# GpSimd waits between the four groups of eight row scatters in both routed feed-forward blocks

### What is the reference?

```python
def _L0_ffn_ref(hidden_states, ...):            # E = 16 experts of width 176, TOP_K = 4, shared width 704
    shared = _silu_and_mul(x @ shared_gate_up_w.T) @ shared_down_w.T
    shared = shared * jax.nn.sigmoid(x @ sgate_w.T)
    routing_weights = jax.nn.softmax(x @ gate_w.T, axis=-1)
    topk_w, topk_ids = jax.lax.top_k(routing_weights, TOP_K)
    for e in experts:
        coef = jnp.sum(jnp.where(topk_ids == e, topk_w, 0.0), axis=-1)
        acc = acc + (_silu_and_mul(x @ w13[e].T) @ w2[e].T) * coef[:, None]
    return shared + acc

x = x + 0.5 * _L0_ffn_ref(_layernorm(x), ...)
x = x + _L0_attn_ref(_layernorm(x), ...)
x = x + 0.5 * _L0_ffn_ref(_layernorm(x), ...)
```

### Which lines change?

`pool` waits, before the scatters of slot kinds 2, 1 and 0, until all eight of the kind just before have landed. `s_scat[k]` gains 16 as each scatter of kind k lands, so the count waited for is 128 in the first block and 256 in the second. The order and number of the scatters stay, and nothing else is changed.

```diff
@@ -695,6 +695,8 @@
                 if f:
                     pool.wait_ge(s_laid, 16 * NE)
                 for k in reversed(range(TOPK)):
+                    if k < TOPK - 1:
+                        pool.wait_ge(s_scat[k + 1], 16 * TT * (f + 1))
                     for t in range(TT):
                         nc.gpsimd.indirect_dma_start(
                             xg_dram, bass.IndirectOffsetOnAxis(ap=slot[:, t, k:k + 1], axis=0),
```

### What does the profiler show before the change?

How to read it: one execution, slowest core, us unless ns; L and a number is a source line. 1 busy time by engine, 2 the same in 40 slices (tenths; PEclk the granted TensorE clock), 3 DMA queues, 4 the chain that set the end, 5 groups by cost and what they waited for, 6 DMA issues and landing times.

```text
span 693.2 us, 14570 instructions
## 1 busy us (share of the span) xinstructions
PE 562.6 (81%) x4310; PEld 301.5 (43%) x4310; DVE 511.9 (74%) x1521; ACT 404.4 (58%) x830; POOL 243.7 (35%) x201
## 2 busy tenths in 40 slices
PE   3896407899890388999998999999979997999960
PEld 2363204677570143333322322333425654777740
DVE  6789805797683967888899888887737574888864
ACT  5477505776460358766674777677776333676630
POOL 3388301778884200000000000000012773887780
PEclk9999758999995589999999999999999997999985
DMA  5388739887677109732222201222200334888868
GB/s 176 99 263 247 245 117 314 155 141 137 104 100 173 54 26 308 223 112 78 81 74 77 78 16 63 78 78 78 78 1 17 114 128 118 150 148 147 137 71 258
DMA packets 78299, 87.71 MB, mean 127 GB/s; under 512 B 5905, under 2 KB 72337, under 8 KB 78226
## 3 DMA queue, kind: packets, MB, share of 16 engines
q1 hardware_dynamic: 55104, 54.93, 26.0%
q0 software_dynamic: 16608, 21.77, 18.7%
q10 hardware_dynamic: 6514, 10.10, 5.1%
HBM read 33.15 MB, written 53.62 MB: 125 GB/s over the span
## 4 chain that ended last, share of the span: by engine, by line
PE 43%; POOL 15%; DMA 13%; issue 12%; DVE 9%; ACT 5%; SPq 3%; DVEq 0%; POOLq 0%; ACTq 0%
POOL xg_dram L699 10%; PE psum L1566 10%; PE psum L1536 9%; DMA acc_dram<-R,add_to 9%; PE psum L1321 7%; PE psum L1549 5%; POOL acc_dram L710 4%; PE psum L1532 3%; PE psum L1553 2%; DVE m_part L1272 2%; DMA R<-acc_dram 2%; SPq L572 1%; ACT kT L859 1%; PE psum L1369 1%; DMA xg_dram<-R,o_tok 1%
## 5 line engine op out<-in xcount | busy, mean ns | idle before, releaser
L1272 DVE TENSOR_REDUCE m_part<-psum 128x1 f32<-128x512 f32 (+3 forms) x304 | 182.4, 657 | 30.7 <-PE psum L1536 29.3
L710 POOL DMA_INDIRECT acc_dram<-R,add_to x94 | 147.7, 1571 | 87.0 <-DVE R L1130 63.5
L885 ACT ACTIVATE R<-psum 128x1024 f32<-128x1024 f32 x144 | 141.0, 1022 | 43.5 <-PE psum L1549 33.3
L1321 PE MATMUL psum<-W_ex,R 128*128 x564 | 104.8, 324 | 3.2 <-ACT R L799 3.0
L726 POOL TENSOR_TENSOR R<-R 128x256 f16<-128x256 f32 x6 | 3.9, 667 | 279.8 <-ACT R L867 279.8
L1536 PE MATMUL psum<-kT,qTs 128*128 128x512 f16 (+3 forms) x384 | 98.6, 330 | 1.9 <-DVE m_part L1272 1.2
L699 POOL DMA_INDIRECT xg_dram<-R,o_tok x64 | 73.0, 1141 | 47.2 <-DVE o_tok L1024 28.3
L1566 PE MATMUL psum<-R,vals 128*32 128x512 f32 x576 | 76.7, 604 | 0.4 <-ACT oT L893 0.2
L799 ACT ACTIVATE R<-psum 128x512 f16<-128x512 f16 x94 | 54.5, 581 | 28.8 <-PE psum L1369 28.8
L1321 PE MATMUL psum<-xT,W_sh 128*128 128x512 f16 x264 | 64.0, 395 | 6.6 <-DVE R L1080 3.7
L1321 PEld LDWEIGHTS psum<-W_ex,R 128*128 128x128 f16 x564 | 52.4, 100 | 26.8 <-issue 5.3
(11 more groups left out here) (196 smaller groups left out, 966.9 us busy)
## 6 DMA issues: line engine op xcount, KB each, us to landing
xg_dram<-pad_sb SPq DMA_DIRECT2D x16, 1296.0 KB, 7.1
R<-xg_dram SPq DMA_DIRECT2D x88, 144.0 KB, 2.5
kT<-w_dram ACTq DMA_DIRECT2D x15, 512.0 KB, 3.9
R<-acc_dram SPq DMA_DIRECT2D x24, 256.0 KB, 5.6
acc_dram<-rot_b SPq DMA_DIRECT2D x3, 1152.0 KB, 7.8
acc_dram<-ex SPq DMA_DIRECT2D x6, 576.0 KB, 3.5
xg_dram<-pad_sb SPq DMA_DIRECT2D x17, 144.0 KB, 1.8
kT<-w_dram SPq DMA_DIRECT2D x4, 384.0 KB, 6.2
```

The lines of the kernel that those rows point to most:

```text
L710: nc.gpsimd.indirect_dma_start(acc_dram[f][n % NA], bass.IndirectOffsetOnAxis(ap=add_to[:, n % 8:n % 8 + 1], axis=0), y_sb[:, n % 4, :], N ...
L885: nc.scalar.activation(prob[:, n % 2, 2 * pair:2 * pair + 2, :].rearrange("p g n -> p (g n)"), psum[:, 1024 * pair:1024 * (pair + 1)], ACT ...
L1272: nc.vector.tensor_reduce(m_part[:, h:h + heads, kt // 4], ps, axis=AX.X, op=ALU.max).then_inc(free_of(e), 1)
L1321: ins = nc.tensor.matmul(o, stat(a, k), mov(b, k), start=first and n == 0, stop=last and n == 3 * k_parts - 1, **kw)
```

### What were the times without the change?

| what | before |
|---|---|
| median of 3 runs | 692.03 us (691.96 to 697.31) |
| the profiled execution's own time | 695.08 us |
| its span | 693.2 us |
| granted TensorE clock, mean | 0.923 of full speed |
| busy: PE / DVE / ACT / POOL | 562.6 / 511.9 / 404.4 / 243.7 us |
| scatters (L699, both blocks) | 64, 73.0 us busy |
| first block's scatters | first starts at 26.95 us, last at 75.36 us |
| second block's scatters | first starts at 533.92 us, last at 575.48 us |

### What happened to the run time?

New time over old: 1.0216, so slower.

| | before | after |
|---|---|---|
| median | 695.22 us (10 runs, 689.40 to 698.08) | 709.90 us (10 runs, 706.33 to 714.93) |
| ratio | | 1.0216, 95% interval 1.0175 to 1.0257 |
| profiled execution, span | 693.2 us | 711.2 us |
| granted TensorE clock, mean | 0.923 | 0.900 |
| first block: first scatter's start to last landing | 52.16 us | 62.64 us |

What follows compares the result with a forecast made beforehand. The prediction took GpSimd's row of scatters to bound the kernel where the change acts. Three waits per block add about 12 us to 692.0 us, making 704 us; less half a microsecond, 703.5 us, range 697.5 to 710 us.

Steps and rivals of the forecast that it cites:

- the direction: Whole kernel: slower by over 1%, chance 0.80; within 1% 0.17, faster by over 1% 0.03.
- the first block's price: At the first block's three boundaries, a 3.75 us landing makes each wait cost 2.7 us: 8 us for three.
- The drain, and not the wait, costs: At each of three boundaries per block, GpSimd loses the landing less 1.26 us, plus some tenths for the semaphore.
- 0.2 us for the wake: At each boundary in both blocks, some tenths are added for the semaphore, estimated at 0.2 us.
- No slack behind the scatters: Both blocks: TensorE idles 16.0 us and 3.9 us for the scatters' ends, so delay passes on by the same time.
- The sum: Both blocks' waits: 8 us in the first, 4 to 6.5 us in the second, taken as about 12 us.
- Half a microsecond taken off for full queues: First block: some scatters are stretched by full queues and may go faster after a pause, so half a microsecond less.
- The base: Whole kernel before the change: 692.0 us, to which the forecast added about 12 us.
- The low clock: Start of attention, experiments' rival: change acts mainly through TensorE's clock staying low longer, 8 us; no chance given.

### Why the direction was right and the first block's price was too low

**Main cause.** The kernel became 15 us slower (ratio 1.0216, interval 1.0175 to 1.0257) because GpSimd, whose row of 32 scatters is on the path to the end in both feed-forward blocks, now stands idle three times in each for its eighth scatter to land. With the waits in the first block alone the ratio was 1.0136, with those in the second alone 1.0062. In the traces with full weight loads, the time from the first block's first scatter to its last landing was 50.9 to 52.2 us where no wait there let all scatters land, and 61.6 to 62.6 us where three did, about 10.6 us more; in the second block it was 43.9 to 44.0 us and 48.0 to 48.3 us, about 4.2 us more. Together that is 14.8 us, beside a loss of 15 us that the interval leaves between 12 and 18 us.

**The drain, and not the wait, costs: right.** A drain is a wait until every scatter issued so far has landed. The forecast priced each as the landing of the last scatter before it, less the 1.26 us pitch at which scatters otherwise follow each other, plus 0.2 us for the wake, the time from the landing to the start of the next scatter. With each wait set one kind back, so that eight scatters were still on their way, the time stayed (693.50 us, ratio 0.9994) and GpSimd was never idle for a landing. In the second block the landing at a boundary was 2.42 to 2.56 us, the next scatter started 0.45 us behind it (562.99 to 563.44 us), and the drain cost 1.6 us: 5.0 us for three, while the scatters' own busy time fell by 1.0 us (33.09 to 32.12 us), so that first start to last landing grew by 4.0 us. The forecast said 4 to 6.5 us. Seven drains in place of three cost 11.3 us there, again 1.6 us each on the mean. The 0.2 us for the wake was an estimate without a row; in the changed kernel it was 0.45 us in this example and 0.26 to 0.27 us at the three boundaries of the first block.

The Trainium skill, "DMA: Bandwidth & Descriptors", section "Anatomy of one DMA — SWDGE (gpsimd) path", puts about 2.0 us of fixed cost on such a DMA, and most of it on the wait for the write's confirmation before the semaphore may rise. The traces agree in size: 2.42 to 2.56 us for 147 KB at the second block's boundaries, where no weight loads ran. That is a time that scatters in a row hide behind each other and a drain lays open.

**No slack behind the scatters: right, to about a microsecond.** The forecast said that a later last scatter moves the rest of the block by as much. From the last landing of the first block to the start of attention it took 157.0 to 159.6 us in all eight traces, whether the landing was at 77.2 or at 98.0 us. TensorE's longest wait for the first sorted tile grew from 16.0 to 26.9 us. In the second block from the last landing to the end it took 111.9 to 115.3 us without drains and 110.9 to 113.2 us with them; a microsecond or so may be given back there, which the spread does not settle. TensorE's wait for the fourth tile grew from 3.9 to 6.4 us.

**The price in the first block: this step failed by size.** The forecast took its landing from the last scatter of all, 3.75 us, and made 2.7 us of each drain, 8 us for three. At the three boundaries the landings took 5.20, 5.16 and 4.25 us, GpSimd was idle 4.40, 4.47 and 3.56 us, and they cost 4.10, 4.17 and 3.26 us over the usual 0.30 us: 11.5 us. The last landing, now without a neighbour, took 2.44 us and gave 1.3 us back. That leaves 10.2 us, with the 0.2 us by which the scatters' own time grew 10.5 us. The last scatter was the wrong sample: in the kernel before it was issued at 75.36 us, where the expert weight loads come thinly (one was issued at 72.38 and the next at 77.75 us), and the boundaries of the changed kernel fall at 36 to 73 us, where ScalarE issued 16 such loads in 41 us (30.32 to 71.06 us). The same view that gave the median landing of 3.2 us gave a longest one of 6.7 us, which warned that 3.75 us was no upper bound. With the weight loads cut to 64 KB each GpSimd's idle time at the same boundaries was 1.89, 1.75 and 1.88 us, and the three waits made the first block 3.4 us longer in place of 10.5 us. So the loads beside the scatters are the cause of the dearer drain.

The same page of the Trainium skill, section "Issuing engines are not separate DMA queues", says that DMAs of different issuing engines end up on the same 16 DMA engines and interleave. The two runs with small loads agree with it: the waits belong to GpSimd's queue and their price was set by ScalarE's.

**The sum: carried on at its low end.** The forecast's own terms, 8 us in the first block and 4 to 6.5 us in the second, give 12 to 14.5 us; it went on with 12. The second block's 4 us then came out, but in part by luck: the idle time alone was 5.0 us, and the 1.0 us by which the scatters there went faster was in no term for that block.

**Half a microsecond taken off for full queues: not borne out.** The forecast held that stretched scatters of the first block (the longest 3.59 us where 0.96 us is usual) come from full queues and shrink after a pause. In the changed kernel the busy time of the first block's scatters did not shrink (39.95 us before, 40.18 us after), and two of the stretched ones, 2.85 us at 41.77 us and 2.03 us at 59.70 us, were the first behind a drain, when no scatter was on its way. Nor are other transfers the reason for the longest: with small weight loads, where the DMA share fell from 0.90 to 0.39 between 40 and 50 us and from 0.85 to 0.37 between 50 and 60 us, the same 3.59 us scatter stood at the same place. In the kernel before, the timelines of GpSimd and then of VectorE show what ran then:

```profile
58.10 1.05 POOL L699 DMA_INDIRECT xg_dram<-R,o_tok  x1 [0.30 <-issue]
59.45 3.59 POOL L699 DMA_INDIRECT xg_dram<-R,o_tok  x1 [0.30 <-issue]
...
58.23 2.50 DVE L1069 SCALAR_TENSOR_TENSOR W_ex<-kT,W_ex 128x192 f16<-128x192 f32 x9
60.64 0.69 DVE L1086 TENSOR_TENSOR R<-R 128x512 f16<-128x512 f32 x1
61.24 0.96 DVE L1045 TENSOR_TENSOR oT<-qTs 128x768 f32<-128x768 f32 x1
```

VectorE had a run of operations with two inputs in SBUF (the on-chip memory), nine weight conversions and two more behind them, up to 62.2 us. The Trainium skill, "GPSIMD Engine Reference", section "Key points", says that GpSimd shares its SBUF interfaces with VectorE and that the two contend when VectorE has two SBUF inputs. The long scatter fits that, but the conversions alone did not stretch the scatter at 58.10 us, which took 1.05 us beside them. No run took these operations away, so the cause of the stretch stays open.

**The base.** The forecast started from three runs with a median of 692.03 us; over 10, 23 and 19 runs the kernel before has 695.22, 694.00 and 692.41 us. Of the 6.4 us between the forecast of 703.5 us and the median of 709.9 us, 3.2 us is the base of this comparison, 2.5 us the first block's price and 0.5 us what was taken off.

**The low clock: no part of it that these runs show.** In the one profiled execution of the changed kernel TensorE stayed at 1.2 GHz (granted clock 0.50) from the start of attention at 248 us to 276 us, and attention took 8 us longer than in that of the kernel before. The stretch was 295.2, 295.5, 295.6, 295.7, 297.5, 299.9, 299.9 and 303.1 us in the eight traces, without order by how much the scatters were delayed: the kernel delayed most, with a drain after every four scatters, had 295.5 us, and one whose waits left GpSimd never idle 299.9 us. The runs of one kernel differ in the same way: those of the changed kernel go from 706.33 us at a mean granted clock of 0.916 to 714.93 us at 0.895. The Trainium skill, "TensorE: Matmul & The Clock Gate", section "What's actually happening", calls the number of matmuls that run at the low clock run-variable for the same kernel, and the traces agree that it varies. The interval on the 15 us leaves room for a share of 3 us at most beyond the scatters' 14.8 us. With small weight loads 2 us of the 9.2 us between the medians stayed unexplained, at a mean granted clock of 0.913 with the waits and 0.921 without, so a small share of the clock is not ruled out. Comparing two single traces end to end would have put 8 us of 18 on the change.

### What carries over to other kernels?

A wait by the issuing queue on its own transfers costs, as these traces have it, the landing of the last one, plus the wake (0.26 to 0.45 us), less the issue pitch (1.26 us), each time it empties the queue; a wait one group behind, which still bounds what is in flight, cost nothing here. Take that landing from the stretch where the wait will stand, with the other queues' traffic in it, and not from the last transfer or from the median. And where runs scatter by a per cent with the clock, measure the change inside the traces, from the first of the instructions it touches to their last landing, and leave the median to confirm the sum.

### What did the runs show of the hardware?

- A scatter of 128 rows of 1,152 bytes landed 2.42 to 2.56 us after its start at the second block's boundaries with three waits there, and 3.8 to 6.8 us after it at those of the first block with full weight loads (5.20, 5.16 and 4.25 us in the changed kernel, 4.04, 3.83 and 6.79 us with the waits in the first block alone). With the weight loads cut to 64 KB each it was 2.9 to 3.4 us there, which includes scatters that were themselves stretched to 1.4 to 1.7 us. One landing of 4.05 us came without weight loads, with a drain after every four scatters in the second block; its cause is open.
- Single scatters are stretched to as much as 3.59 us before the change and 3.98 us with the waits in the first block alone. Cutting the weight loads left the longest at 3.59 us, at the same place, and the first block's 32 scatters busy for 39.5 us (39.95 us before). With a drain after every four scatters the longest took 1.58 us, and the 32 were busy for 33.5 us.
